# Two graph layers on one core: gathers further ahead, weight loads on another queue, a bias on another engine

## The chip, the cores and the metric

One Trainium2 chip, one core. The metric is the device time of one execution of the whole kernel in microseconds (us). TensorE (PE) does matmuls, VectorE (DVE) and ScalarE (ACT) element-wise work, GpSimd (POOL) issues the indirect DMAs and does a little arithmetic, SyncE (SP) issues the plain DMAs.

## The reference

N = 50000 rows of x with D = 96 columns, E = 25000 edges (src, dst), sorted by dst, 32 edge attributes. All in float32. Cut to what matters:

```python
h = relu(layernorm(x))
a = h;  a = relu(mean_over_edges(a[src], dst) @ Wl1.T + bl1 + a @ Wr1.T)
a = mean_over_edges(a[src], dst) @ Wl2.T + bl2 + a @ Wr2.T
x = x + a
h = relu(layernorm(x))
edge_input = concat([h[src], edge_attr])
messages = gelu(edge_input @ mW1 + mb1) @ mW2 + mb2
gates = sigmoid(gelu(edge_input @ gW1 + gb1) @ gW2 + gb2)
aggregated = segment_sum(messages * gates, dst)
update = gelu(concat([h, aggregated]) @ uW1 + ub1) @ uW2 + ub2
g = h + update
out = x + layernorm(g) * ln_g + ln_b
```

## The kernel before

The work is cut into 49 steps of 1024 rows (8 rows a partition) and, beside them, 49 units of 512 edges (four columns of 128). Four passes run one after the other, with a barrier between; within a pass every engine walks through ticks, and a part with lag k works on unit t - k at tick t (`ticks`, `at_lags`).

A first block (from L229) loads the indices, the weights and the attributes. SyncE issues all of it in order: three index loads, the sorted line, two fill rows, then 21 weight loads (L247), one copy of the attributes (L248), and then eight (EARLY_FILLS) of 25 fills (L226). A fill writes the bias of a layer into the right half of 2000 rows of a table in DRAM, 80 x 25 pieces of 384 bytes. A second block sorts the edges if they aren't sorted (they are, so it only branches). A third block (L424 to L433) has ten small VectorE instructions that number the rows: `half_i` and `row_i` say where the sum of an edge column goes.

Passes 1 to 3 have the same frame. GpSimd gathers the source rows of a unit by four indirect DMAs (`gather`, L477), and later scatters the unit's sums by four more (`scatter`, L482). Between them VectorE, ScalarE and TensorE turn the gathered rows into messages, sum equal destinations by a matmul with a mask (`same`), carry sums over from column to column, and multiply by a weight; a last VectorE instruction writes the unit's result (L638 in pass 1, L920 in pass 2, L1217 in pass 3), on which the scatter waits. Beside it the dense rows flow through SyncE's loads and stores and the same engines.

The order of GpSimd's work is written by hand. Pass 1: `ticks(UNITS, (0, fetch), (8, put))`: fetch(u), then put(u - 8). Pass 2 has lag 7, pass 3 lag 9. A fetch waits until the slot of its rows is free (six slots in pass 1, four in passes 2 and 3), and put(0) waits for all fills of its table: `first` in pass 1, `second` in pass 2, zeros in `third` in pass 3. In pass 1 SyncE's tick is load (x rows), load_line (the sorted destinations, broadcast), two more fills of `first` while there are any, from tick 12 on one fill of `second`, and the store of step t - 6. VectorE's `finish` (L638) waits for the scatter that used its slot of `sums`, four slots in pass 1. Masks are built in pass 1 into `same`, a tile of 196 x 128 columns, which passes 2 and 3 read.

Pass 4 computes the update and the second layernorm. SyncE loads three tiles a step (`before`, `third`, and `both`, twice as wide) and stores one. VectorE's step (L1569 scale, L1530 statistics, L1575 finish, L1539 to L1552 moments, L1522 add) begins with the small `shift` (L1561) of the step before. GpSimd adds ln_b to the x half of `both` (`bias`, L1501, 128 x 768) and takes the power -0.5 of the variance (`root2`, L1509, 128 x 8):

```python
ticks(STEPS, (0, bias), (3, root2))        # GpSimd
at_lags(STEPS, (0, 3, 4, 5), step)         # VectorE: new, old, shifted, last
ticks(STEPS, (1, gelu), (4, normalize2))   # ScalarE
```

The variance of step n goes from VectorE (L1552) to GpSimd (L1509), back to VectorE (L1561), to ScalarE (L1615, normalize2), and to VectorE again (L1569, L1575), whose result is stored.

Of the kernel before, what the change touches and what calls it, by code (L numbers as in the profile page):

```python
# [11 lines left out]
P = 128  # L12
D = 96
# [18 lines left out]
SPARE = 4 * Q  # L32
# [19 lines left out]
EARLY_FILLS = 8  # L52
# [16 lines left out]
def use(n, slots):  # L69
    return n // slots + 1  # L70
# [16 lines left out]
def gnn_kernel(nc, x, src, dst, edge_attr, Wl1t, bl1, Wr1t, Wl2t, bl2, Wr2t, mW1, mb1, mW2, mb2, gW1, gb1, gW2, gb2,  # L87
               uW1, ub1, uW2, ub2, ln_g, ln_b, out):
    ctx = ExitStack()
    with ctx:  # L90
# [137 lines left out]
        with nc.Block() as block:  # L228
            @block.sync  # L229
            def _(sp):  # L230
# [5 lines left out]
                sp.dma_start(fill2[:, :], bl2.broadcast_to([FILL_LINES, D])).then_inc(s_fill_rows, 16)  # L236
                loads = [(wr1[:, :], Wr1t), (wl1[0:D, 0:D], Wl1t), (wl1[D:W, 0:D], bl1),
# [10 lines left out]
                sp.dma_start(attr_sorted.rearrange("(p a) n -> p (a n)", p=P),  # L248
                             edge_attr.rearrange("(p a) n -> p (a n)", p=P)).then_inc(s_attr, 16)
# [162 lines left out]
        with nc.Block() as block:  # L412
            @block.vector
            def _(dve):
                step = [0]

                def done(instruction):
                    step[0] += 1
                    instruction.then_inc(row_step, 1)
                    dve.wait_ge(row_step, step[0])  # L420

                a, b, c = scr

                done(nc.vector.tensor_copy(dst_f[:, :], dst_i[:, :]))  # L424
                done(nc.vector.tensor_tensor(a[:, :], dst_i[:, :], next_i[:, :], ALU.not_equal))
                done(nc.vector.tensor_scalar(b[:, :], dst_f[:, :], float(N), None, ALU.is_lt))
                done(nc.vector.tensor_tensor(a[:, :], a[:, :], b[:, :], ALU.mult))
                done(nc.vector.tensor_copy(c[:, :], row_i[:, :]))
                done(nc.vector.tensor_tensor(b[:, :], dst_f[:, :], c[:, :], ALU.subtract))
                done(nc.vector.tensor_tensor(b[:, :], b[:, :], a[:, :], ALU.mult))  # L430
                done(nc.vector.tensor_tensor(b[:, :], b[:, :], c[:, :], ALU.add))
                done(nc.vector.tensor_copy(row_i[:, :], b[:, :]))
                done(nc.vector.tensor_scalar(half_i[:, :], b[:, :], 2.0, 1.0, ALU.mult, ALU.add))  # L433

# [81 lines left out]
        def first_pass():  # L516
# [9 lines left out]
            sums = piece(work, 4, Q * D)  # L526
# [3 lines left out]
            gathered = [sem(f"a_gathered{s}") for s in range(6)]  # L530
            stored = [sem(f"a_stored{s}") for s in range(3)]
            scattered = [sem(f"a_scattered{s}") for s in range(4)]
# [20 lines left out]
            with nc.Block() as block:  # L553
                @block.sync
                def _(sp):
# [38 lines left out]
                def _(pool):  # L594
                    def fetch(u):
                        s = u % 6
                        if u >= 6:
                            pool.wait_ge(msgs_done, u - 5)
                        gather(pool, u, by_tile(edge_rows[:, s, :]), x, gathered[s])

                    def put(u):
                        if u == 0:
# [3 lines left out]
                                by_tile(sums[:, u % 4, :]), scattered[u % 4])  # L606

                    ticks(UNITS, (0, fetch), (8, put))
                    for s in range(4):
                        pool.wait_ge(scattered[s], 16 * Q * len(range(s, UNITS, 4)))  # L610

                @block.vector
                def _(dve):
                    nc.vector.memset(line[:, 0, 0:1], -1)

# [6 lines left out]
                    def stats_of_edges(u):  # L622
                        dve.wait_ge(gathered[u % 6], 16 * Q * use(u, 6))
                        for k in range(Q):
                            last = nc.vector.bn_stats(bn[:, u % 2, T + k, :], edge_rows[:, u % 6, k * D:(k + 1) * D])
                        last.then_inc(stats_done, 1)
# [6 lines left out]
                    def finish(u):  # L633
                        s = u % 4
                        dve.wait_ge(inverted, u + 1)
                        if u >= 4:
                            dve.wait_ge(scattered[s], 16 * Q * (u // 4))
# [71 lines left out]
                def _(act):  # L709
# [18 lines left out]
                    def rectify(u):  # L728
# [3 lines left out]
                        for k in range(Q):  # L732
                            last = nc.scalar.activation(msgs[:, s, k, 0:D], edge_rows[:, u % 6, k * D:(k + 1) * D],
# [81 lines left out]
        def second_pass():  # L815
# [27 lines left out]
            with nc.Block() as block:  # L843
# [38 lines left out]
                def _(pool):  # L882
# [13 lines left out]
                    ticks(UNITS, (0, fetch), (7, put))  # L896
# [135 lines left out]
        def third_pass():  # L1032
# [49 lines left out]
            with nc.Block() as block:  # L1082
# [41 lines left out]
                def _(pool):  # L1124
# [12 lines left out]
                    ticks(UNITS, (0, fetch), (9, put))  # L1137
# [290 lines left out]
        def fourth_pass():  # L1428
# [5 lines left out]
            hid_rows = piece(of_masks, 3, T * D)  # L1434
            agg_rows = piece(of_masks, 3, T * D)
            biased_rows = piece(of_masks, 7, T * D)
# [6 lines left out]
            hid_in = [sem(f"u_hid{s}") for s in range(3)]  # L1443
            agg_in = [sem(f"u_agg{s}") for s in range(3)]
# [265 lines left out]
```

## Time and profile before

| | us |
|---|---|
| median of 3 runs (lowest, highest) | 2079.59 (2076.51, 2081.99) |
| the profiled execution, its own time | 2078.01 |
| its span, first to last instruction | 2076.4 |
| busy: PE, DVE, ACT, POOL | 1561.9, 1131.7, 1004.0, 1374.6 |
| mean granted TensorE clock | 0.856 |

A row of a timeline gives the start in us from the span's start, the time in us, the engine, the line, the operation, what it writes and reads, how many were merged, and in brackets the idle time of that engine ahead of it with what ended it.
### The profile page before, as it was taken

How to read it: one execution, taken by the hardware profiler on the slowest of the kernel's cores; microseconds unless marked ns; L12 is line 12 of the kernel's file. 1: busy time of each engine (PE TensorE's matmuls, PEld its weight loads, DVE VectorE, ACT ScalarE, POOL GpSimd, SP SyncE). 2: the span in 40 equal slices, each digit the busy share in tenths (PEclk: the TensorE clock that was granted, in tenths of full speed). 3: DMA queues.
4: the chain of work that ended last, by engine and by line, in shares of the span. 5: the costliest groups of instructions: out<-in, count | busy, mean ns of one | idle time of the engine just before them, and what ended most of it. 6: DMA issues, size and time to landing. Idle time of an engine off the chain costs nothing. (4 is left out here: it accounts for less than half of the span.)

```text
span 2076.4 us, 30521 instructions
## 1 busy us (share of the span) xinstructions
PE 1561.9 (75%) x9094; PEld 1236.5 (60%) x9094; DVE 1131.7 (55%) x4673; ACT 1004.0 (48%) x2550; POOL 1374.6 (66%) x1288
## 2 busy tenths in 40 slices
PE   0567777777748777887674799998899857878785
PEld 0356665666636666675553477777777736656564
DVE  0455556555613222233221688787777528787886
ACT  0355656565622222232220588887787524454454
POOL 0617777777767777777776567777777745555553
PEclk9778878888868888898886799999998978888887
DMA  7996877854429999996662688888777467777773
GB/s 196 243 249 181 219 209 210 217 154 140 113 67 289 280 283 285 309 304 198 209 190 60 207 272 256 272 273 267 257 261 256 152 227 257 250 262 240 256 263 108
DMA packets 371978, 464.19 MB, mean 224 GB/s; under 512 B 258292, under 2 KB 284148, under 8 KB 371752
## 3 DMA queue, kind: packets, MB, share of 16 engines
q1 hardware_dynamic: 327912, 385.10, 61.6%
q0 software_dynamic: 43904, 77.15, 13.2%
q8 instruction: 75, 1.23, 0.2%
q14 instruction: 87, 0.71, 0.1%
HBM read 260.42 MB, written 205.01 MB: 224 GB/s over the span
## 5 line engine op out<-in xcount | busy, mean ns | idle before, releaser
L451 PE MATMUL psum<-ones,ident 128*128 128x512 f32 x468 | 235.2, 646 | 132.6 <-PEq L412 49.4
L477 POOL DMA_INDIRECT work<-in_x,src_i x196 | 195.2, 996 | 111.4 <-issue 111.1
L482 POOL DMA_INDIRECT first<-work,half_i x196 | 196.4, 1002 | 103.5 <-issue 58.5
L477 POOL DMA_INDIRECT work<-second,src_i x196 | 193.0, 985 | 86.2 <-issue 57.6
L721 ACT ACTIVATE work<-work,shift,rstd 128x96 f32<-128x96 f32 (+1 forms) x392 | 150.2, 454 | 195.5 <-DVE shift L690 195.5
L477 POOL DMA_INDIRECT work<-first,src_i x196 | 196.6, 1003 | 70.7 <-issue 58.5
L482 POOL DMA_INDIRECT third<-work,row_i x196 | 197.8, 1009 | 59.9 <-issue 56.5
L482 POOL DMA_INDIRECT second<-work,half_i x196 | 197.6, 1008 | 59.7 <-issue 58.8
L451 PEld LDWEIGHTS psum<-ones,ident 128*128 128x128 f32 x468 | 92.5, 210 | 225.3 <-issue 169.6
L1509 POOL TENSOR_TENSOR rstd<-var_eps,minus_half 128x8 f32<-128x8 f32 x49 | 108.7, 2218 | 176.2 <-DVE var_eps L1552 176.2
L470 DVE SCALAR_TENSOR_TENSOR aggs<-follows,aggs,psum 97x128 f32<-97x128 uint8 x585 | 199.0, 340 | 1.2
L968 ACT ACTIVATE work<-psum 128x384 f32<-128x384 f32 (+1 forms) x98 | 45.4, 489 | 240.6 <-DMA second<-work 176.1
L768 PE MATMUL psum<-ident,work 128*96 128x128 f32 (+1 forms) x392 | 68.4, 307 | 112.6 <-ACT work L721 112.6
L1615 ACT ACTIVATE same<-psum,shift,rstd 128x96 f32<-128x96 f32 (+1 forms) x392 | 131.7, 442 | 42.8 <-DVE shift L1561 42.7
L1282 ACT ACTIVATE work<-work,shift,rstd 128x96 f32<-128x96 f32 (+1 forms) x392 | 150.4, 460 | 0.0
L1604 ACT ACTIVATE work<-psum 96x512 f32<-96x512 f32 (+1 forms) x98 | 54.3, 590 | 193.7 <-PE psum L1634 193.7
L999 PEld LDWEIGHTS psum<-wr,work 96*128 96x128 f32 (+1 forms) x784 | 124.5, 226 | 35.8 <-issue 18.0
L1651 PEld LDWEIGHTS psum<-uw,work 97*128 97x128 f32 (+1 forms) x784 | 122.4, 223 | 33.5 <-issue 13.8
L1649 PE MATMUL psum<-same,ident 128*128 128x384 f32 (+1 forms) x196 | 98.0, 586 | 50.5 <-ACT same L1615 49.1
L996 PE MATMUL psum<-work,ident 128*128 128x384 f32 (+1 forms) x196 | 101.8, 608 | 45.1 <-ACT work L968 45.1
L1417 PE MATMUL psum<-uw1n,work 97*128 97x96 f32 (+1 forms) x784 | 114.4, 292 | 21.9 <-ACT work L1294 11.2
L768 PEld LDWEIGHTS psum<-ident,work 128*96 128x96 f32 (+1 forms) x392 | 45.6, 139 | 141.7 <-ACT work L721 135.3
(125 smaller groups left out, 3875.0 us busy)
## 6 DMA issues: line engine op xcount, KB each, us to landing
work<-in_x SPq DMA_DIRECT2D x96, 384.0 KB
work<-first SPq DMA_DIRECT2D x48, 768.0 KB
work<-second SPq DMA_DIRECT2D x48, 768.0 KB
both<-work SPq DMA_DIRECT2D x48, 768.0 KB
same<-both SPq DMA_DIRECT2D x48, 768.0 KB
first<-fill SPq DMA_DIRECT2D x25, 750.0 KB, 10.4
second<-fill SPq DMA_DIRECT2D x25, 750.0 KB
third<-zeros SPq DMA_DIRECT2D x25, 750.0 KB
```

The costliest lines, as they stand in the source:

```text
L451: nc.tensor.matmul(by_tile(bank(7, 512)), ident[:, :], ones[:, :].rearrange("p (a i) -> p a i", a=1).broadcast_to([P, Q, P]), start=True, ...
L470: nc.vector.scalar_tensor_tensor(out=aggs[0:W, s, k * P:(k + 1) * P], in0=follows[0:W, u * Q + k, :], scalar=before, in1=bank(4 + s, 512)[ ...
L477: pool.indirect_dma_start(to[:, k, :], None, table, at).then_inc(done, 16)
L482: pool.indirect_dma_start(table, at, of[:, k, :], None).then_inc(done, 16)
L721: last = nc.scalar.activation(normed[0:p, s, k * D:(k + 1) * D], x_rows[0:p, s4, k * D:(k + 1) * D], ACT.Relu, bias=shift[0:p, s, k:k + 1] ...
L768: last = nc.tensor.transpose(bank(v % 2, 512)[0:D, k * P:k * P + p], normed[0:p, s, (h * H + k) * D:(h * H + k + 1) * D], ident[0:p, 0:p])
L999: last = nc.tensor.matmul(bank(2 + h, 512)[0:p, k * D:(k + 1) * D], cols[0:D, v % 4, k * P:k * P + p], wr2[:, :], start=False, stop=k == H ...
L1282: last = nc.scalar.activation(in_rows[0:p, n % 3, at + D:at + 2 * D], in_rows[0:p, n % 3, at:at + D], ACT.Relu, bias=shift[0:p, s, k:k + 1 ...
L1417: last = nc.tensor.matmul(bank(OUT, 512)[0:p, k * D:(k + 1) * D], row_cols[0:W, h, k * P:k * P + p], uw1n[:, :], start=True, stop=True)
L1509: pool.tensor_tensor(rstd2[:, s, :], var_eps2[:, s, :], minus_half[:, :], ALU.pow)\
L1615: last = nc.scalar.activation(result_rows[0:p, s4, t * D:(t + 1) * D], bank(OUT + (2 * n + h) % OUTS, H * D)[0:p, k * D:(k + 1) * D], ACT. ...
L1651: last = nc.tensor.matmul(to[0:p, k * D:(k + 1) * D], cols[0:W, v % 4, k * P:k * P + p], uw2[:, :], start=False, stop=k == H - 1)
```

## The change

Five edits. (1) The weight and attribute loads are issued by ScalarE, and no fill goes out in the first block: pass 1's SyncE ticks issue all 25 fills of `first`, two a tick in ticks 0 to 12, and those of `second` one tick later. (2) The ten numbering instructions move from a block of their own into pass 1's VectorE part. (3) In pass 1 GpSimd fetches 20 units before put(0) and stays max(20 + u / 2, u + 10) ahead; the gathered rows of units 0 to 27 lie in 14 slots at the end of `same`, whose masks are written later, those of the other units in the six slots of before; `sums` has eight slots. SPARE grows from 16 to 32, more spare rows behind the tables. (4) The lag of put goes from 7 to 5 in pass 2 and from 9 to 8 in pass 3. (5) In pass 4 the bias moves from GpSimd to VectorE, behind the add, at lag 2; the shift goes from the start of the next step to the end of its own; ScalarE's order becomes normalize2, gelu; the two narrow loads have four slots instead of three, the biased rows five instead of seven.

```diff
-SPARE = 4 * Q
+SPARE = 8 * Q
-EARLY_FILLS = 8
+AHEAD = 20
+ROW_SCRATCH = 100
+TAIL_SLOTS = 14
+TAIL_UNITS = 28
...
+            @block.scalar
+            def _(act):
...
-                sp.wait_ge(s_const, 1)
+                act.wait_ge(s_const, 1)
                 for dest, source in loads:
-                    sp.dma_start(dest, source).then_inc(s_weights, 16)
-                sp.dma_start(attr_sorted..., edge_attr...).then_inc(s_attr, 16)
-                sp.wait_ge(s_fill_rows, 32)
-                for c in range(EARLY_FILLS):
-                    fill_half(sp, c, first, fill1, s_filled1)
-                sp.wait_ge(s_line, 16)
+                    act.dma_start(dest, source).then_inc(s_weights, 16)
+                act.dma_start(attr_sorted..., edge_attr...).then_inc(s_attr, 16)
...
-            sums = piece(work, 4, Q * D)
+            sums = piece(work, 8, Q * D)
+            def edge_slot(u):
+                return tail[:, u % TAIL_SLOTS, :] if u < TAIL_UNITS else edge_rows[:, (u - TAIL_UNITS) % 6, :]
...
-                        at = EARLY_FILLS + 2 * n
-                        for c in range(at, min(at + 2, FILLS)):
+                        if n == 0:
+                            sp.wait_ge(s_fill_rows, 32)
+                        for c in range(2 * n, min(2 * n + 2, FILLS)):
                             fill_half(sp, c, first, fill1, s_filled1)
-                        if 0 <= n - 12 < FILLS:
-                            fill_half(sp, n - 12, second, fill2, s_filled2)
+                        if 0 <= n - 13 < FILLS:
+                            fill_half(sp, n - 13, second, fill2, s_filled2)
...
                     def fetch(u):
-                        s = u % 6
-                        if u >= 6:
+                        if TAIL_SLOTS <= u < TAIL_UNITS:
+                            pool.wait_ge(msgs_done, u - TAIL_SLOTS + 1)
+                        if u >= TAIL_UNITS + 6:
                             pool.wait_ge(msgs_done, u - 5)
-                        gather(pool, u, by_tile(edge_rows[:, s, :]), x, gathered[s])
+                        gather(pool, u, by_tile(edge_slot(u)), x, gathered_in(u))
...
-                    ticks(UNITS, (0, fetch), (8, put))
+                    fetched = 0
+                    for u in range(UNITS):
+                        while fetched < min(max(AHEAD + u // 2, u + 10), UNITS):
+                            fetch(fetched)
+                            fetched += 1
+                        put(u)
...
                     nc.vector.memset(line[:, 0, 0:1], -1)
+                    number_rows()
...
-                    ticks(UNITS, (0, fetch), (7, put))
+                    ticks(UNITS, (0, fetch), (5, put))
...
-                    ticks(UNITS, (0, fetch), (9, put))
+                    ticks(UNITS, (0, fetch), (8, put))
...
-                    ticks(STEPS, (0, bias), (3, root2))
+                    ticks(STEPS, (3, root2))
...
+                    def bias(n):
+                        p, s = lines(n), n % 4
+                        dve.wait_ge(loaded[s], arrivals(n, 4))
+                        if n >= 5:
+                            dve.wait_ge(result, n - 4)
+                        v = in_rows[0:p, s, :].rearrange("p (t d) -> p t d", t=T)
+                        nc.vector.tensor_tensor(by_tile(biased_rows[0:p, n % 5, :], T), v[:, :, 0:D],
+                                                per_column(lnb[0:p, :], p, T), ALU.add).then_inc(biased, 1)
...
-                    def step(new, old, shifted, last):
-                        if shifted is not None:
-                            shift2_by(shifted)
+                    def step(new, loading, old, last):
...
                         if new is not None:
                             add(new)
+                        if loading is not None:
+                            bias(loading)
+                        if old is not None:
+                            shift2_by(old)
-                    at_lags(STEPS, (0, 3, 4, 5), step)
+                    at_lags(STEPS, (0, 2, 3, 5), step)
...
-                    ticks(STEPS, (1, gelu), (4, normalize2))
+                    ticks(STEPS, (4, normalize2), (1, gelu))
```

## Rows read from the trace of the kernel before

**Rows 1.** Windows of pass 4: busy us by engine (count), PEclk, DMA share, GB/s.

```profile
1800.00:1900.00 100.00, 79.57 (x394) 59.68 (x393) 79.61 (x216) 49.21 (x130) 52.32 (x26) 0.85 0.77 256
```

**Rows 2.** Timeline of the start: first weight issue, the fills, the first numbering instruction.

```profile
4.12 0.42 SPq L247 DMA_DIRECT2D wr<-in_Wr1t  x1
...
13.12 34.31 SPq L226 DMA_DIRECT2D first<-fill  x8
...
50.50 0.26 DVE L424 CAST dst_f<-dst_i 128x196 f32<-128x196 int32 x1 [45.29 <-PEq L325]
```

**Rows 3.** SyncE's issues in pass 1: the loads that open ticks 1, 6 and 8.

```profile
59.77 5.11 SPq L561 DMA_DIRECT2D work<-in_x  x1
...
109.88 3.99 SPq L561 DMA_DIRECT2D work<-in_x  x1
...
135.81 0.79 SPq L561 DMA_DIRECT2D work<-in_x  x1
```

**Rows 4.** GpSimd's timeline in pass 1: first and 36th gather, first scatter.

```profile
55.32 1.19 POOL L477 DMA_INDIRECT work<-in_x,src_i  x1 [52.00 <-issue]
...
99.86 0.94 POOL L477 DMA_INDIRECT work<-in_x,src_i  x1 [0.30 <-issue]
144.91 1.00 POOL L482 DMA_INDIRECT first<-work,half_i  x1 [44.11 <-DMA first<-fill]
```

**Rows 5.** Pass 2: GpSimd's first gather, first and last unit's scatter; VectorE's results (L920), first to last start.

```profile
621.17 0.99 POOL L477 DMA_INDIRECT work<-first,src_i  x1 [11.23 <-POOLq L108]
...
662.87 1.15 POOL L482 DMA_INDIRECT second<-work,half_i  x1 [0.30 <-issue]
...
1129.79 0.97 POOL L482 DMA_INDIRECT second<-work,half_i  x1 [0.30 <-issue]
...
L920 DVE TENSOR_TENSOR work<-psum,inv_deg x49: 553/558/559, 654.7 to 1116.1; 128x384 f32<-128x384 f32 x49
```

**Rows 6.** Pass 3: GpSimd's first scatter and VectorE's first result; last unit's add; unit 44.

```profile
1206.99 0.94 POOL L477 DMA_INDIRECT work<-second,src_i  x1 [3.76 <-ACT work L1271]
...
1212.14 1.00 POOL L482 DMA_INDIRECT third<-work,row_i  x1 [0.47 <-issue]
...
1210.79 0.56 DVE L1217 COPY work<-psum 128x384 f32<-128x384 f32 x1 [1.69 <-PE psum L1387]
...
1622.77 0.56 DVE L1150 TENSOR_TENSOR work<-work 128x384 f32<-128x384 f32 x1 [0.52 <-DMA work<-second,src_i]
...
1644.89 0.56 DVE L1217 COPY work<-psum 128x384 f32<-128x384 f32 x1 [4.77 <-PE psum L1387]
...
1646.19 0.96 POOL L482 DMA_INDIRECT third<-work,row_i  x1 [0.30 <-issue]
```

**Rows 7.** One step of pass 4: scale, add, power, bias, shift.

```profile
1717.57 0.95 DVE L1569 TENSOR_TENSOR same<-same,lng 128x768 f32<-128x768 f32 x1
...
1721.18 0.95 DVE L1522 TENSOR_TENSOR same<-same 128x768 f32<-128x768 f32 x1
...
1721.35 2.30 POOL L1509 TENSOR_TENSOR rstd<-var_eps,minus_half 128x8 f32<-128x8 f32 x1 [3.73 <-DVE var_eps L1552]
...
1723.62 1.80 POOL L1501 TENSOR_TENSOR same<-same,lnb 128x768 f32<-128x768 f32 x1
...
1723.68 1.77 DVE L1561 SCALAR_TENSOR_TENSOR shift<-total,rstd 128x8 f32<-128x8 f32 x1 [1.54 <-POOL rstd L1509]
```

**Rows 8.** Operations of VectorE and GpSimd that overlap, in pass 4 and in pass 3.

```profile
1963.16 1.65 POOL L1509 TENSOR_TENSOR rstd<-var_eps,minus_half 128x8 f32<-128x8 f32 x1 [3.72 <-DVE var_eps L1552]
...
1963.36 0.96 DVE L1522 TENSOR_TENSOR same<-same 128x768 f32<-128x768 f32 x1 [0.28 <-issue]
...
1158.55 0.55 DVE L1150 TENSOR_TENSOR work<-work 128x384 f32<-128x384 f32 x1
1159.02 0.95 DVE L1163 TENSOR_TENSOR work<-work 128x768 f32<-128x768 f32 x1
...
1158.62 1.31 POOL L477 DMA_INDIRECT work<-second,src_i  x1 [0.30 <-issue]
```

More of the change, by code:

```diff
@@ L411, in gnn_kernel @@
         row_step = sem("row_step")
[L412 to L433, printed above, removed]
         def rows_of(table, n, a, b, lo=0, hi=D):
@@ L525, in first_pass, with gathered_in, gathered_count @@
             line = piece(work, 3, 4 + Q * P).bitcast(INT32)
-            sums = piece(work, 4, Q * D)
+            sums = piece(work, 8, Q * D)
+            tail = same[:, :, :].rearrange("p e i -> p (e i)")[:, EP - TAIL_SLOTS * Q * D:EP]\
+                .rearrange("p (s n) -> p s n", s=TAIL_SLOTS)
+            assert (TAIL_UNITS + 6) * Q * P < EP - TAIL_SLOTS * Q * D and TAIL_UNITS % TAIL_SLOTS == 0
+            def edge_slot(u):
+                return tail[:, u % TAIL_SLOTS, :] if u < TAIL_UNITS else edge_rows[:, (u - TAIL_UNITS) % 6, :]
+            def gathered_in(u):
+                return gathered[u % TAIL_SLOTS if u < TAIL_UNITS else TAIL_SLOTS + (u - TAIL_UNITS) % 6]
+            def gathered_count(u):
+                return 16 * Q * (u // TAIL_SLOTS + 1 if u < TAIL_UNITS else (u - TAIL_UNITS) // 6 + 1)
             loaded = [sem(f"a_loaded{s}") for s in range(4)]
             line_in = [sem(f"a_line{s}") for s in range(3)]
-            gathered = [sem(f"a_gathered{s}") for s in range(6)]
+            gathered = [sem(f"a_gathered{s}") for s in range(TAIL_SLOTS + 6)]
             stored = [sem(f"a_stored{s}") for s in range(3)]
-            scattered = [sem(f"a_scattered{s}") for s in range(4)]
+            scattered = [sem(f"a_scattered{s}") for s in range(8)]
             stats_done = sem("a_stats")
@@ L605, in put @@
                         scatter(pool, u, first.rearrange("r (h d) -> (r h) d", h=2), half_i,
-                                by_tile(sums[:, u % 4, :]), scattered[u % 4])
-                    ticks(UNITS, (0, fetch), (8, put))
-                    for s in range(4):
-                        pool.wait_ge(scattered[s], 16 * Q * len(range(s, UNITS, 4)))
+                                by_tile(sums[:, u % 8, :]), scattered[u % 8])
+                    fetched = 0
[4 more added lines that the diff above has]
+                        put(u)
+                    for s in range(8):
+                        pool.wait_ge(scattered[s], 16 * Q * len(range(s, UNITS, 8)))
                 @block.vector
@@ L614, in _, with number_rows, done @@
                     nc.vector.memset(line[:, 0, 0:1], -1)
+                    def number_rows():
+                        step = [0]
+                        def done(instruction):
+                            step[0] += 1
+                            instruction.then_inc(row_step, 1)
+                            dve.wait_ge(row_step, step[0])
+                        a, b, c = [same[:, k:k + 2, :].rearrange("p e i -> p (e i)")[:, 0:EDGE_TILES]
+                                           for k in range(ROW_SCRATCH, ROW_SCRATCH + 6, 2)]
+                        done(nc.vector.tensor_copy(dst_f[:, :], dst_i[:, :]))
+                        done(nc.vector.tensor_tensor(a[:, :], dst_i[:, :], next_i[:, :], ALU.not_equal))
+                        done(nc.vector.tensor_scalar(b[:, :], dst_f[:, :], float(N), None, ALU.is_lt))
+                        done(nc.vector.tensor_tensor(a[:, :], a[:, :], b[:, :], ALU.mult))
+                        done(nc.vector.tensor_copy(c[:, :], row_i[:, :]))
+                        done(nc.vector.tensor_tensor(b[:, :], dst_f[:, :], c[:, :], ALU.subtract))
+                        done(nc.vector.tensor_tensor(b[:, :], b[:, :], a[:, :], ALU.mult))
+                        done(nc.vector.tensor_tensor(b[:, :], b[:, :], c[:, :], ALU.add))
+                        done(nc.vector.tensor_copy(row_i[:, :], b[:, :]))
+                        done(nc.vector.tensor_scalar(half_i[:, :], b[:, :], 2.0, 1.0, ALU.mult, ALU.add))
+                    number_rows()
                     def stats_of_rows(n):
@@ L732, in rectify @@
                         for k in range(Q):
[L733 removed]
+                            last = nc.scalar.activation(msgs[:, s, k, 0:D], edge_slot(u)[:, k * D:(k + 1) * D],
                                                         ACT.Relu, bias=shift[:, s, T + k:T + k + 1],
@@ L1442, in fourth_pass @@
             loaded = [sem(f"u_loaded{s}") for s in range(4)]
-            hid_in = [sem(f"u_hid{s}") for s in range(3)]
-            agg_in = [sem(f"u_agg{s}") for s in range(3)]
+            hid_in = [sem(f"u_hid{s}") for s in range(4)]
+            agg_in = [sem(f"u_agg{s}") for s in range(4)]
             stored = [sem(f"u_stored{s}") for s in range(4)]
```

53 lines of the change are left out of this document (23 added, 30 removed).

## The prediction

> **What bounds the kernel now.** I read the engine-by-slice table first, then the chain of waits, then the timeline of each queue at the places where the chain changes hands. Passes 1 to 3 are bound by the number of instructions that GpSimd issues. Each pass has 196 gathers and 196 scatters, and between the first scatter of pass 1 and the last nothing else sets the pace: the stretch runs from 144.91 to 609.94 (the next pass's first gather less the idle time before it), with 40 units of four gathers and 49 units of four scatters, 356 instructions in 465.0 us, 1.306 us each [rows 4, 5]. The other engines finish their part of a unit well before its scatter goes out. So an edit helps passes 1 to 3 only if GpSimd starts earlier, idles less or has fewer instructions; none is removed here.
>
> Pass 1 has two holes. GpSimd's first gather comes at 55.32, because SyncE spends 34.3 us on issuing eight fills inside the first block. And it stops at 100.8, 36 gathers in, until the last of 25 fills lands at 144.6: 44.1 us [rows 2, 4]. Pass 4 is bound by a loop between VectorE and GpSimd: scale, statistics and moments on VectorE up to the add (3.61 us), the power on GpSimd, which starts 0.17 us after the add does and takes 2.30 us, and then the small shift, which takes 1.77 us because it runs beside GpSimd's 1.80 us bias. That is 7.80 us a step, and 42 steps of 49 keep this beat [rows 7].
>
> **Start and pass 1.** The 22 weight and attribute issues take 9.0 us on SyncE (4.12 to 13.12), 0.41 us each [rows 2]. No row shows a DMA issued by ScalarE; I take the same price, and bound it from both sides by starting it at 0 or at 4.12: the block then ends at 9 to 13, say 11. From the last fill issue (47.43) to the row numbering 3.1 us pass, and from there 4.8 us to the first gather, 3.4 us of it the ten numbering instructions that now run inside pass 1, beside the gathers [rows 2, 4]. They delay VectorE's first masks by 3.4 us; the cover is the 40 and more us for which GpSimd waits for fills anyway. First gather: 11 + 3.1 + 1.4 = 15.5, 40 us earlier.
>
> The fills do not come 40 us earlier. All 25 now go out two a tick. A tick without a store took 10.0 us (59.77 to 109.88, five ticks), one with a store 13.0 us (109.88 to 135.81, two) [rows 3]. After the change: six ticks of 10 from 15 to 75, six of 13 to 153, the last issue 2 us later, and 7 us for landing (the tick at 135.81 issued the last fill at about 137.6, and GpSimd was let go at 144.6 [rows 3, 4]). That is 162. All ticks at 10.0 give 144; gathers in the ticks with stores, where none ran before, could add 1 to 2 us a tick, 174. I take 162 because both kinds of tick are measured.
>
> By then GpSimd has issued 80 gathers, not 36: 80 x 1.25 = 100 us from 15.5, done at 116; slots 14 to 19 wait for messages that are long finished. It then idles 46 us, as before. What is left is 392 - 80 = 312 instructions, 312 x 1.306 = 407.5, so the pass's last scatter is out at 570 against 609.9: **-40** (bounds -28 and -58). For the first twenty units a put has only half a fetch between it and the next, a beat of 7.8 us; the other engines must keep it. Eight results are ready when the fills land (eight slots of sums), and this backlog covers them even at 9 us a unit. The deeper fetch limit removes no instruction; its gain is only that work is moved into the wait.
>
> **Pass 2, scatters two ticks sooner.** GpSimd does not idle once between 621.17 and its last scatter, so nothing can be gained from the order. The first scatter went out at 662.87, after 32 gathers; now it stands behind 24, at 621.2 + 30.4 = 651.6, while the first result is ready at 654.7 + 0.6 = 655.3 [rows 5]. **+4** of new idle time, with all later instructions queued behind that wait. At the tail the last gather is two units' scatters later relative to the scatters, 10.2 us; the last result was ready at 1116.7 for the scatter at 1129.79 [rows 5], 13 us, so this just fits. Bounds 0 and +8 (the tail's margin used up).
>
> **Pass 3, one tick sooner.** GpSimd now meets the first scatter after gather 8, at 1203.2, and the result is ready at 1211.35; before it idled 3.76 + 0.47 us here [rows 6]: +4 to +5. At the tail VectorE's step 48 waits for the last gather, which moves by about 9.5 us (one unit of scatters and the new idle). The result of unit 44 was ready at 1645.45 for a scatter at 1646.19, 0.7 us to spare; it becomes about 1655, the scatter's turn 1650.8: +4. Sum **+9**, bounds 0 (results that come sooner than the gathers let me think) and +12.
>
> **Pass 4, the bias moved.** GpSimd loses 1.80 us a step, VectorE gains an operation of the form of the scale beside it, 0.87 us from start to start, and the shift falls to its own length. What decides is whether the power, which waits for the add, must also wait for the bias right behind it. The power took 1.65 us when it started before the add, and the add beside it took its usual 0.96; it took 2.30 when the add was already running. So the add delays the power's start by 0.65, and a running power delays nothing [rows 7, 8]. And at 1158.55 in pass 3 two VectorE operations with two SBUF inputs each follow one another while GpSimd issues a gather: the gather took 1.31 us, 0.36 over its usual 0.95; it waited for the first (over at 0.48), not for the second (over at 1.35) [rows 8]. So the power slips in between, the bias is hidden beside it, and the loop is 3.61 + 0.17 + 2.30 + 0.03 + 0.08 = 6.20 us. At that beat two more limits stand just below: DMA was busy 0.77 of 7.8 us = 6.0 us a step, TensorE 0.80 of it = 6.2 us at a granted clock of 0.85 [rows 1]. Three limits within 0.2 us don't interlock without loss; I take 6.6 (bounds 6.2 and 7.1). 42 x (7.80 - 6.6) = 50, less 2 us for two tail steps that now carry a bias: **-48** (bounds -65 and -27). The fourth slots for loads are paid for by two fewer bias slots and cost nothing; ScalarE's new order is hidden, it is busy half the time.
>
> The Trainium skill, page "SBUF — State Buffer", section "Who interferes with whom", speaks against this: an operation of VectorE with two SBUF inputs and a reading GpSimd instruction block each other, the first to start keeping the pair for its whole instruction. With the add and the bias back to back the sum would then be that of the first rival below.
>
> **Sum.** -40 + 4 + 9 - 48 = -75 on the profiled run of 2078.0 (span 2076.4), so 2003; the median of the three runs is 1.6 above the profiled one: **2005**. Chance 0.50.
>
> **Rivals.**
> - The power waits for add and bias, or the bias waits for the power. Loop 6.20 + 0.87 = 7.07, pass 4 gives -31 + 2 = -29, total 2024. For it: the shift's 1.77 us beside GpSimd's bias. Against: rows 8. Chance 0.20.
> - Pass 4 reaches its loop of 6.2 and the sooner scatters cost nothing, because results come earlier once GpSimd is less ahead: -40 - 65 = -105, 1975. Chance 0.15. For it: the loop alone gives 6.2, and both other limits stand at or below it; against: TensorE at 0.85 has nothing to spare there.
> - The fills take all that was moved: 16 us a tick with stores and gathers, release at 181, pass 1 gives -21, total 2024. The change then does not do what it says, gather while fills land for profit. Chance 0.09.
> - Slower. In pass 2, while fills and loads fill the DMA queues, each scatter must wait for its own result. The result needs the gather issued two ticks (20.8 us) ahead of it; the first took 14.1 us from its fourth gather's last issue (641.2) to 655.3 [rows 5]. Beyond 20.8 every us is paid in each of some 25 units of that stretch; it takes 24 us, 10 more than measured, to make +80 and 2085. Chance 0.03.
> - All gains fail together, no change: 0.03.
>
> About 0.3% is what a measurement of this kernel can tell from no change. Faster by more 0.94, same 0.03, slower 0.03. The range takes in the second rival most of the way and both that end at 2024, with the fills at their upper bound: 1968 to 2042.
>
> **What would show it.** First gather near 15; fills released near 162, with about 46 us of idle before the first scatter; pass 1's last scatter near 570. One idle of 4 us before pass 2's first scatter and none in its middle. 8 us before pass 3's first scatter, one gap near unit 44. In pass 4 the shift at 0.17 us, the power still at 2.30 and the step at 6.2 to 7; a power of 3.2 us shows the first rival. Wrong would be: gaps before most scatters of pass 2, a step of 7.8 in pass 4, or a release later than 175.

## The result, and the profile after

The changed kernel took **1977.48 us** (median of 4 runs, 1969.73 to 1978.58) against 2078.25 for the kernel before on the same chip (2076.51 to 2081.99): ratio **0.9497**, 95% interval 0.9479 to 0.9515. The quotient of the two medians is 0.9515, at the upper end of that interval. The prediction was 2005, its range 1968 to 2042. The profiled execution took 1977.26 us, its span 1975.7. One execution of a later experiment (three edits, twenty-two ahead) took 2860.56 us where its five others took 1919 to 1926, and its ratio leaves it out.

The table follows the span of one profiled execution of each kernel through the stages, read from GpSimd's rows: each pass runs from its first gather to the end of its last scatter, the last one from there to the end of the span.

| stage | before, us | after, us | change | forecast |
|---|---|---|---|---|
| start and pass 1, end of last scatter | 609.9 | 562.5 | -47.5 | -40 |
| barrier | 11.2 | 11.4 | +0.1 | 0 |
| pass 2 | 513.4 | 515.8 | +2.4 | +4 |
| barrier | 7.6 | 6.9 | -0.7 | 0 |
| pass 3 | 529.3 | 544.9 | +15.7 | +9 |
| pass 4 | 405.0 | 334.3 | -70.7 | -48 |
| sum | 2076.4 | 1975.7 | -100.7 | -75 |

**Start and pass 1.** GpSimd's timeline in the changed kernel, the rows that answer to [rows 4]:

```profile
18.59 1.19 POOL L457 DMA_INDIRECT same<-in_x,src_i  x1 [15.29 <-issue]
...
154.70 1.07 POOL L462 DMA_INDIRECT first<-work,half_i  x1 [34.13 <-DMA first<-fill]
```

SyncE's issues in pass 1 of the changed kernel, the loads that open ticks 1, 6 and 12 and the last fill, which answer to [rows 3]:

```profile
25.18 3.33 SPq L555 DMA_DIRECT2D work<-in_x  x1
...
73.80 3.52 SPq L555 DMA_DIRECT2D work<-in_x  x1
...
144.85 1.47 SPq L555 DMA_DIRECT2D work<-in_x  x1
...
147.32 0.57 SPq L229 DMA_DIRECT2D first<-fill  x1
```

The first gather starts 37 us sooner than before. A tick without a store took 9.7 us (25.18 to 73.80, five ticks) and one with a store 11.8 (73.80 to 144.85, six). All 80 gathers that run ahead are done at 120.6, GpSimd then idles 34.1 us, and the first scatter goes out at 154.70. Before it went out at 144.91 [rows 4]: it is now 9.8 us later, and the pass still ends 47.5 us sooner, because 44 more gathers lie ahead of it (44 x 1.306 = 57.5).

**Pass 2 and pass 3.** GpSimd's timeline of the changed kernel: the first scatter of pass 2, the first of pass 3, and the three units of pass 3's tail whose first scatter had to wait. They answer to [rows 5] and [rows 6]:

```profile
608.41 1.52 POOL L462 DMA_INDIRECT second<-work,half_i  x1 [3.95 <-DVE work L945]
...
1165.30 0.99 POOL L462 DMA_INDIRECT third<-work,row_i  x1 [8.91 <-DVE work L1242]
...
1597.32 0.97 POOL L462 DMA_INDIRECT third<-work,row_i  x1 [2.63 <-DVE work L1242]
...
1608.08 0.96 POOL L462 DMA_INDIRECT third<-work,row_i  x1 [5.97 <-DVE work L1242]
...
1616.28 0.97 POOL L462 DMA_INDIRECT third<-work,row_i  x1 [3.41 <-DVE work L1242]
```

Each bracket is time in which GpSimd waited for a result of VectorE. Pass 2 has one such gap. Pass 3 has 8.9 us ahead of its first scatter, where 3.8 stood before [rows 6] on the gather in front of it, and three gaps of 12.0 us together at units 42 to 44, where there was none.

**Pass 4.** One window of 100 us of the changed kernel (columns as in [rows 1]), then one step on VectorE and GpSimd, which answers to [rows 7]:

```profile
1800.00:1900.00 100.00, 84.05 (x489) 63.70 (x487) 88.99 (x292) 59.08 (x164) 36.60 (x16) 0.98 0.95 318
```

```profile
1713.11 0.95 DVE L1595 TENSOR_TENSOR same<-same,lng 128x768 f32<-128x768 f32 x1
...
1716.74 0.95 DVE L1538 TENSOR_TENSOR same<-same 128x768 f32<-128x768 f32 x1
1717.61 0.95 DVE L1548 TENSOR_TENSOR same<-same,lnb 128x768 f32<-128x768 f32 x1
1719.22 0.17 DVE L1587 SCALAR_TENSOR_TENSOR shift<-total,rstd 128x8 f32<-128x8 f32 x1 [0.65 <-POOL rstd L1525]
1719.30 0.95 DVE L1595 TENSOR_TENSOR same<-same,lng 128x768 f32<-128x768 f32 x1
...
1716.90 2.28 POOL L1525 TENSOR_TENSOR rstd<-var_eps,minus_half 128x8 f32<-128x8 f32 x1 [3.91 <-DVE var_eps L1578]
```

From scale to scale (1713.11 to 1719.30) a step takes 6.19 us, where it took 7.80. The power still takes 2.28 and ends at 1719.18; VectorE is done with the bias at 1718.56, waits 0.65 us for the power, and the shift is back to 0.17 us. The granted clock is 0.98 in place of 0.85.

### The profile page after: what moved, and what is told of

It is laid out like the page before. It is cut to its first block and busy times, and to the rows that moved or that the text cites. A ratio compares the mean times of both kernels' runs of the same rounds, so it can differ in the third digit from the quotient of the medians.

```text
span 1975.7 us, 30510 instructions
## 1 busy us (share of the span) xinstructions
PE 1510.4 (76%) x9094; PEld 1208.5 (61%) x9094; DVE 1098.5 (56%) x4722; ACT 1009.4 (51%) x2550; POOL 1289.2 (65%) x1239
## 5 line engine op out<-in xcount | busy, mean ns | idle before, releaser
L431 PE MATMUL psum<-ones,ident 128*128 128x512 f32 x468 | 227.2, 628 | 89.6 <-PEq L111 35.0
L937 DVE TENSOR_TENSOR work<-work 128x384 f32<-128x384 f32 x49 | 27.5, 560 | 372.3 <-DMA work<-first,src_i 372.3
L1009 PE MATMUL psum<-ident,work 128*96 128x128 f32 (+1 forms) x392 | 72.0, 333 | 115.6 <-DVE work L931 113.9
L793 PE MATMUL psum<-ident,work 128*96 128x128 f32 (+1 forms) x392 | 67.8, 311 | 110.5 <-ACT work L746 110.5
L457 POOL DMA_INDIRECT same<-in_x,src_i x112 | 111.1, 992 | 49.1 <-issue 48.5
L1024 PEld LDWEIGHTS psum<-wr,work 96*128 96x128 f32 (+1 forms) x784 | 120.5, 220 | 35.6 <-issue 17.9
L1009 PEld LDWEIGHTS psum<-ident,work 128*96 128x96 f32 (+1 forms) x392 | 50.4, 149 | 136.0 <-DVE work L931 129.8
L793 PEld LDWEIGHTS psum<-ident,work 128*96 128x96 f32 (+1 forms) x392 | 46.9, 141 | 137.0 <-ACT work L746 126.3
L1679 PEld LDWEIGHTS psum<-uw,work 97*128 97x128 f32 (+1 forms) x784 | 104.8, 195 | 27.3 <-issue 2.6
```

The lines of the kernel that those rows point to most:

```text
L431: nc.tensor.matmul(by_tile(bank(7, 512)), ident[:, :], ones[:, :].rearrange("p (a i) -> p a i", a=1).broadcast_to([P, Q, P]), start=True, ...
L457: pool.indirect_dma_start(to[:, k, :], None, table, at).then_inc(done, 16)
L793: last = nc.tensor.transpose(bank(v % 2, 512)[0:D, k * P:k * P + p], normed[0:p, s, (h * H + k) * D:(h * H + k + 1) * D], ident[0:p, 0:p])
L1009: last = nc.tensor.transpose(bank(v % 2, 512)[0:D, k * P:k * P + p], in_rows[0:p, s, at:at + D], ident[0:p, 0:p])
L1024: last = nc.tensor.matmul(bank(2 + h, 512)[0:p, k * D:(k + 1) * D], cols[0:D, v % 4, k * P:k * P + p], wr2[:, :], start=False, stop=k == H ...
```

## The experiments

Ten kernels ran, each beside runs of the kernel before on its own chip. "At 2079.6" is the ratio times the median of before that the case began with, so that rows can be compared; the intervals are 4 to 7 us wide to either side, and a difference of two rows carries both, some 5 to 10 us: the -3 is no difference, the two -13 are just clear of it.

| kernel | median, us | ratio to before (95%) | at 2079.6 | against the change |
|---|---|---|---|---|
| the change | 1977.5 | 0.9497 (0.9479 to 0.9515) | 1975.0 | |
| only pass 4 changed | 2009.6 | 0.9654 (0.9624 to 0.9684) | 2007.6 | +33 |
| only start and pass 1 changed | 2033.7 | 0.9776 (0.9744 to 0.9807) | 2033.0 | +58 |
| bias back on GpSimd | 2049.9 | 0.9854 (0.9822 to 0.9887) | 2049.2 | +74 |
| statistics split | 1940.7 | 0.9339 (0.9314 to 0.9363) | 1942.1 | -33 |
| ten ahead | 2022.2 | 0.9707 (0.9679 to 0.9735) | 2018.7 | +44 |
| twenty-six ahead | 1964.2 | 0.9435 (0.9408 to 0.9462) | 1962.1 | -13 |
| pass 3 lag 9 | 1963.1 | 0.9434 (0.9406 to 0.9461) | 1961.9 | -13 |
| pass 2 lag 7 | 1973.5 | 0.9481 (0.9457 to 0.9505) | 1971.7 | -3 |
| three edits, 24 ahead | 1906.7 | 0.9158 (0.9134 to 0.9181) | 1904.5 | -70 |
| three edits, 22 ahead | 1923.6 | 0.9240 (0.9215 to 0.9265) | 1921.5 | -54 |

### Only pass 4 changed

The kernel before, with the changed kernel's fourth pass in place of its own:

```
-ticks(STEPS, (0, bias), (3, root2))       # GpSimd
+ticks(STEPS, (3, root2))
...
-at_lags(STEPS, (0, 3, 4, 5), step)        # VectorE: bias behind the add
+at_lags(STEPS, (0, 2, 3, 5), step)
```

> The kernel before with the changed fourth pass alone (bias and add on VectorE, power on GpSimd, four buffers for the two sides of the add). Theory: the whole 70.7 us that pass 4 gained come from within the pass, whatever ran ahead of it; step 6.19 us, pass 334 us, kernel 2006 to 2014 us. Rival: part of pass 4's gain comes from how pass 3 now ends (its last scatters sooner or later beside the first loads) or from the granted clock (0.98 in place of 0.85); then the step is over 6.4 us and the kernel takes more than 2018.

Measured 0.9654, that is -72 us of the -105 of the whole change (both from the column at 2079.6): the theory holds. The step is 6.19 us here too (powers at 1763.82 and 1770.01), and from the pass's clearing of its bias row (1695.21) to the end of the span 327.3 us pass, 326.5 in the changed kernel (1649.22 to 1975.7). The profiled execution's span, 2022.5, lies above the median; the surplus is ahead of pass 4.

### Only start and pass 1 changed

The changed kernel with passes 2 to 4 of before (lags 7 and 9, bias on GpSimd).

> The changed kernel with passes 2, 3 and 4 as before, so that only the start and pass 1 are changed. Theory: pass 1's last scatter ends at 562 us as in the changed kernel, against 609.9 before, and all of the 47.5 us reach the end: kernel 2028 to 2035 us. Rival: the gain is partly lost again at the barrier (the second fill and pass 1's stores finish later than the scatters) and passes 2 to 4 are slower beside what is left of them; then the kernel takes 2040 or more.

Measured 0.9776, -47 us; pass 1's last scatter ended at 562.35 and pass 2 began at 573.71, as in the changed kernel. All of pass 1's gain reaches the end. -47 and -72 make -119, while the change as a whole gave -105: the 14 us between, known to some 10, agree with what passes 2 and 3 lost.

### Bias back on GpSimd

```
-ticks(STEPS, (3, root2))
+ticks(STEPS, (3, root2), (2, bias))       # GpSimd; the bias leaves VectorE
```

> The changed kernel with the last pass's bias back on GpSimd, right behind the power, and all else as changed (order on VectorE, four buffers). Theory: the bias took GpSimd 1.80 us and VectorE's shift took 1.77 in place of 0.17 beside it, so the step gets longer by about 1.6 us of VectorE's time less the 0.96 of the bias that leaves it: 6.8 to 7.8 us a step, kernel 2010 to 2060. Rival: the gain of pass 4 came from the two more buffers and from the order of VectorE's work, and the bias's engine makes no difference: step 6.2 to 6.4, kernel 1977 to 1990.

Measured 0.9854, 74 us more than the change, at the upper end of what the theory gave; the rival falls. The window and one step of this kernel:

```profile
1800.00:1900.00 100.00, 79.61 (x382) 58.45 (x381) 80.88 (x221) 47.21 (x130) 51.60 (x26) 0.83 0.76 250
```

```profile
1766.43 2.30 POOL L1525 TENSOR_TENSOR rstd<-var_eps,minus_half 128x8 f32<-128x8 f32 x1 [3.73 <-DVE var_eps L1577]
1768.70 1.81 POOL L1534 TENSOR_TENSOR same<-same,lnb 128x768 f32<-128x768 f32 x1
1774.23 2.30 POOL L1525 TENSOR_TENSOR rstd<-var_eps,minus_half 128x8 f32<-128x8 f32 x1 [3.73 <-DVE var_eps L1577]
...
1768.76 1.77 DVE L1586 SCALAR_TENSOR_TENSOR shift<-total,rstd 128x8 f32<-128x8 f32 x1 [1.54 <-POOL rstd L1525]
```

The step is 7.80 us again (1766.43 to 1774.23), with the shift at 1.77 beside GpSimd's bias. The order of VectorE's other work and the four load buffers, which this kernel keeps, bring nothing by themselves. That the bias stands beside the shift is the whole cost: 1.77 in place of 0.17 makes 1.60 us, and the step is 1.61 longer than 6.19.

### Statistics split

This is the experiment on the limit that holds the 6.19 us. The step's statistics are the same instructions in two halves; the first half of the next step is put behind the moments, so that the power can start before the add:

```
 moments2(2, old)
+if loading is not None:
+    stats2(loading, 0)                     # half 0 of the next step, from PSUM
 if new is not None:
     add(new)
...
-stats2(old)
+stats2(old, 1)
```

> The changed kernel with bn_stats of the first half of a step moved behind the moments of the step before it, ahead of the add, in pass 4 (the same instructions in another order on VectorE). What it tells is which limit holds the 6.19 us step. Theory: GpSimd's power starts while VectorE reads PSUM in bn_stats, takes 1.65 us in place of 2.29, the shift no longer waits 0.65 us for it, and the step falls to the next limit, DMA at a busy share of 0.96 already: 5.9 to 6.0 us, the pass 9 to 13 us shorter, kernel 1964 to 1969. Rival: DMA or TensorE holds the step already at 6.19; the wait for the power goes and another wait of the same length takes its place, kernel within 3 us of 1977.

Measured 0.9339: 33 us less than the change, three times what the theory gave. The windows and one step of this kernel (in a window's row VectorE's busy time is the third):

```profile
1700.00:1800.00 100.00, 91.23 (x556) 70.51 (x555) 99.39 (x330) 67.59 (x187) 29.44 (x18) 1.00 1.00 362
1800.00:1900.00 100.00, 90.40 (x550) 69.76 (x548) 99.35 (x336) 66.87 (x184) 30.81 (x19) 1.00 1.01 364
```

```profile
1800.67 0.75 DVE L1555 BATCH_NORM_STATS2 bn<-psum 128x6 f32<-128x96 f32 x4
1801.34 0.94 DVE L1538 TENSOR_TENSOR same<-same 128x768 f32<-128x768 f32 x1
1802.19 0.95 DVE L1548 TENSOR_TENSOR same<-same,lnb 128x768 f32<-128x768 f32 x1
1803.06 0.16 DVE L1587 SCALAR_TENSOR_TENSOR shift<-total,rstd 128x8 f32<-128x8 f32 x1
...
1806.10 0.75 DVE L1555 BATCH_NORM_STATS2 bn<-psum 128x6 f32<-128x96 f32 x4
...
1800.83 1.64 POOL L1525 TENSOR_TENSOR rstd<-var_eps,minus_half 128x8 f32<-128x8 f32 x1 [3.80 <-DVE var_eps L1578]
```

The power starts in the statistics, takes 1.64 and is over at 1802.47, before the shift's turn; the shift waits for nothing. The step is 5.43 us (1800.67 to 1806.10) and VectorE is 99% busy: **VectorE is the limit now, neither DMA nor TensorE**: DMA's share is 1.00 too, but no wait of VectorE is left that could be put down to it. I had read DMA's busy share of 0.96 as a limit. It was not one: the bytes of a step are 319 GB/s x 6.19 us = 1.97 MB in the changed kernel and 363 x 5.43 = 1.97 MB here, yet the same bytes kept the DMA engines busy 5.9 us of a step there and 5.4 us here (share times step), as 6.0 us before.

The add starts 0.51 us into the power and takes its usual 0.94, and the power its usual 1.64. This is what the prediction read from [rows 8] and here it holds throughout: the 49 powers take 1.64 to 1.68 us, and the 45 adds that start inside one take 0.94.

### Ten, twenty-six, twenty-four and twenty-two units ahead

```
-AHEAD = 20
+AHEAD = 9          # and 26; 24 and 22 in the two kernels with three edits
```

> The changed kernel with ten units gathered ahead of the first scatter in place of twenty (AHEAD = 9, and the loop then keeps ten ahead). Theory: while the fills land GpSimd has nothing but gathers to do, so each gather taken out of that time stands behind it: 10 units x 4 gathers x 1.306 us = 52 us; GpSimd idles some 86 us ahead of its first scatter, pass 1 ends near 614 us, and the kernel takes 2025 to 2032 us. Rival: the gain of pass 1 is its earlier start and the fills' earlier end alone (first gather 18.6 against 55.3, last fill 147 against 189), and the gathers made ahead are given back later, since VectorE or the scatters set the pace; then pass 1 ends within 15 us of 562 and the time is 1977 to 1992.

> The changed kernel with twenty-six units gathered ahead in place of twenty. Theory: 34.1 us of GpSimd's time ahead of the first scatter are idle, and 24 more gathers at 1.306 us take 31.3 of them; pass 1 ends near 531 us and the kernel takes 1944 to 1950 us. Rival A: the gathers from unit 14 on wait for their buffers (for the messages of unit u - 14), and ScalarE's messages wait for sums that can't be scattered yet: the last of the gathers then go out only behind the first scatters, and at most half of the 31 us comes, 1960 to 1970. Rival B: more gathers beside the fills delay the last fill by what they bring (24 x 32 KB), and the first scatter comes 3 to 10 us later: 1950 to 1957.

GpSimd's timeline with ten units ahead: the first scatter.

```profile
158.54 1.00 POOL L462 DMA_INDIRECT first<-work,half_i  x1 [88.83 <-DMA first<-fill]
```

With ten ahead pass 1 ended at 615.3, 52.9 us later than with twenty, and even 5.4 later than in the kernel before, although the first gather started 36 us sooner. So the earlier start alone is worth nothing: it ends in an idle time of 88.8 us. The fills, of which none goes out in the first block now, let GpSimd go 13.6 us later than before (158.54 against 144.91). The last of them was issued at 147.32 in the changed kernel and at 137.64 before; the "147 against 189" of the rival above is a misreading. The gain is the number of gathers that are moved into the wait for the fills, each at its 1.3 us. At the end of the kernel 44 us are left, which agrees with the 48 by which the spans of the profiled executions differ (2024.0 and 1975.7); the 2022.2 lies just under the 2025 to 2032 of the theory.

Whether twenty ahead needs edits (1) and (2) at all is not shown, as no run leaves them out. An estimate from the rows: the 80 gathers took 102.0 us (18.59 to 120.57); started at 55.32, as before, they would be done at 157.3, only 2.6 us behind the first scatter's 154.70.

With twenty-six ahead, 13 us came instead of 31. GpSimd's timeline of that kernel, the first gathers of the units that waited, then the first scatter:

```profile
139.37 0.94 POOL L457 DMA_INDIRECT same<-in_x,src_i  x1 [2.87 <-ACT msgs L758]
...
150.05 0.94 POOL L457 DMA_INDIRECT same<-in_x,src_i  x1 [6.01 <-ACT msgs L758]
...
161.44 0.94 POOL L457 DMA_INDIRECT same<-in_x,src_i  x1 [6.70 <-ACT msgs L758]
166.43 1.00 POOL L462 DMA_INDIRECT first<-work,half_i  x1 [0.30 <-issue]
```

Units 23 to 25 wait for messages of 14 units back, at about one tick of ScalarE each, and the scatters stand behind them in GpSimd's queue: the first goes out at 166.4, 11.7 us later. That is the wait of rival A and its price, but not its whole account: it starts at unit 23 and not 14, and these gathers still go out ahead of the first scatter. Rival B falls: the last fill was issued at 150.88, and with ten ahead, 64 gathers fewer, at 151.05.

### Pass 3 lag 9, pass 2 lag 7

```
-ticks(UNITS, (0, fetch), (8, put))        # pass 3
+ticks(UNITS, (0, fetch), (9, put))
```

```
-ticks(UNITS, (0, fetch), (5, put))        # pass 2
+ticks(UNITS, (0, fetch), (7, put))
```

> The changed kernel with pass 3's scatters nine units behind their gathers again, as before. Theory: of pass 3's 544.9 us against 529.3 before, all 15.7 come from the sooner scatter: gaps on GpSimd at units 0 to 4 (25.2 us against 20.9) and at units 42 to 44 (12.0 against none). So pass 3 goes back to 529 to 534 us, GpSimd runs without a gap at units 42 to 44, and the kernel ends 11 to 16 us sooner, at 1962 to 1966. Rival: the longer pass 3 is the work of something else in the change (where the buffers lie, SPARE's size, the bank of scatters), and then the pass stays at 543 to 547 us and the time at 1975 to 1980.

> The changed kernel with pass 2's scatters seven units behind their gathers again. Theory: pass 2 took 515.8 us against 513.4 because of one gap of 3.9 us on GpSimd ahead of its first scatter, so with lag 7 the gap goes, the pass takes 512 to 514 us, and the kernel ends 2 to 4 us sooner. Rival: the sooner scatter takes as much off the pass's tail as it costs at its head, as only five scatters are left behind the last gather; then the pass is within 1 us of 515.8 and the time does not change.

With lag 9 in pass 3 the kernel is 13 us faster and the pass takes 535.1 us (1096.51 to 1631.62), so the sooner scatter was a loss, as forecast. GpSimd's timeline there: the first scatter, and the only gap left in the tail.

```profile
1165.83 0.99 POOL L462 DMA_INDIRECT third<-work,row_i  x1 [0.46 <-issue]
...
1606.46 0.96 POOL L462 DMA_INDIRECT third<-work,row_i  x1 [1.90 <-DVE work L1242]
```

The pass is 5.9 us longer than before all the same, and my 529 to 534 missed by 1. Its gaps are as before but for the 1.9 us shown; its gathers and scatters took 396.3 us of busy time against 391.0, and the same edit in the kernel with only pass 1 changed gave 534.0 with 392.5 busy and 5.2 us of gaps in the tail. The pass varies from one execution to the next, as all traces together show: with lag 9 it took 528.4 to 538.6 us (six traces, the kernel before among them, mean 533.0), with lag 8 it took 537.2 to 544.9 (six, mean 541.1). So the sooner scatter costs about 8 us, and the 15.7 of the table set a short execution of before against the longest of all.

With lag 7 in pass 2 the gap ahead of the first scatter is gone (617.62, 0.30 idle), and the pass takes 515.8 us, exactly what it took with the gap; the kernel is the same within its interval. The forecast of 512 to 514 missed, and taken alone this run speaks for the rival. The gathers and scatters were busy 396.8 us there against 393.2, which takes up the 3.9 us. All traces together lean the other way: lag 7 took 513.4 to 515.8 us (four, mean 514.1), lag 5 took 513.5 to 518.6 (eight, mean 516.3). A cost of 2 us is likely, and not settled.

### Three edits together

Statistics split, lag 9 in pass 3, twenty-four or twenty-two ahead.

> The changed kernel with three edits together: bn_stats split in pass 4 (as in the run that split it), pass 3's scatters nine units behind, and twenty-four units gathered ahead in pass 1. Theory, from the single runs: pass 4's step stays at 5.43 us (38 us less than in the changed kernel), pass 3 is 8 to 12 us shorter. With twenty-six ahead the last gathers waited for ScalarE's messages (unit u waits for the messages of unit u - 14) and the first scatter came at 166.4 us in place of 154.7; with twenty-four the last wait ends near 155 us, so the first scatter comes at 157 to 160 and 16 gathers x 1.306 = 21 us less stand behind it: pass 1 ends at 543 to 549 us in place of 562. Kernel 1908 to 1922 us. Rival: from unit 22 on each unit's gathers wait one tick of ScalarE whatever stands behind them, the first scatter comes at 163 or later, and pass 1 ends at 550 us or more: 1922 to 1932.

> As the kernel with three edits, but with twenty-two units gathered ahead. Theory: these two more units (8 gathers, 10.4 us) find their messages done, nothing waits, the first scatter stays at 154 to 157 us, and pass 1 ends 10 us sooner than with twenty, at 551 to 554 us; kernel 1916 to 1928 us, 4 to 10 us more than with twenty-four. Rival: what is gathered ahead of twenty is given back by later waits for messages in the middle of the pass (5.5 us at 307 us in the run with twenty-six), and the two kernels agree within 3 us.

With twenty-four: ratio **0.9158**, so 0.9158 / 0.9497 = 0.964 of the changed kernel, worked out over the kernel before since the two did not run side by side. That beats both kernels. GpSimd's timeline of the two, first scatter with twenty-four and with twenty-two:

```profile
158.82 1.00 POOL L462 DMA_INDIRECT first<-work,half_i  x1 [16.04 <-DMA first<-fill]
```

```profile
159.29 1.25 POOL L462 DMA_INDIRECT first<-work,half_i  x1 [27.07 <-DMA first<-fill]
```

Only twenty-four waits for messages, once and 0.47 us, and pass 1 ends at 547.2 and 557.0: 9.8 us apart, for 8 gathers x 1.306 = 10.4. Both first scatters come over 4 us later than in the changed kernel (other traces with twenty ahead have 155.9 to 157.7); so twenty-two missed its 154 to 157 and its 551 to 554, while twenty-four came in as forecast, its time 1 us under the range. Over the whole span the two profiled executions are 7.4 us apart (1914.9 and 1922.3). The medians are 17 apart, where 4 to 10 were forecast; the profiled execution with twenty-four was the slowest of six, 9.8 us above its median, and no faster one was traced.

## Why the prediction was right, and where it was off

- **What bounds passes 1 to 3** held: GpSimd's issues at 1.306 us each. In the changed kernel 312 instructions from 154.70 to 562.45 make 1.307. With ten ahead pass 1 gained nothing.
- **Start.** First gather 15.5 forecast, 18.59 measured. The price of an issue on ScalarE, taken from SyncE's rows, was right (0.42 us). The rest of the block was underestimated by 3 us, and it cost nothing, as GpSimd idled 34 us afterwards.
- **Fills.** The step that failed in size is "six of 13 to 153": a tick with a store took 11.8, and the release came at 154.7 for 162. The 13.0 rested on two ticks of [rows 3]. That is the 7.5 us by which pass 1 beat its term. Gathers beside the fills (third rival) did not hurt: with 40 of them the release came at 158.54, with 80 at 154.7 to 157.7.
- **Pass 2**: +4 forecast, +2.4 measured, the gap at its place and 3.95 us long.
- **Pass 3**: +9 forecast, +15.7 in this trace and +8 over six traces of either lag, so the term was about right. The mechanism was right too (lag 9 brings 13 us back, 9.8 in the trace). At the start the size was right too: the gaps on GpSimd up to the first scatter are 25.2 us against 20.9, +4.3 for +4 to +5. In the tail the term was one gap of 4 at unit 44; there were three here, at units 42 to 44, of 12.0 us, and in the five other traces with lag 8 two or three, of 5.4 to 9.5 together. The step that failed is "the result of unit 44 ... becomes about 1655": it checked one unit by its slack of 0.7 us, when units 42 and 43, with 7.6 and 3.9 to spare before, had to wait too.
- **Pass 4**: -48 forecast, -70.7 measured, most of the miss. The loop was worked out as 6.20 and is 6.19. What failed is the step behind it: "Three limits within 0.2 us don't interlock without loss; I take 6.6". There were no three limits. Both of the others were busy shares read at the old beat. TensorE's went with the clock: 0.80 x 7.8 = 6.2 us busy at 0.85, then 0.84 x 6.19 = 5.2 at 0.98, and 0.91 x 5.43 = 4.9 at 1.00. DMA's busy time a step fell too, as the split statistics show. Had I taken the loop, the sum would have been -92 and the time 1988.
- **The bias beside the power**: no extra wait, the shift at 0.17, the power at 2.28 to 2.32 in all steps with an add but one. The first rival (7.07 a step, 2024) falls. The second rival had pass 4 right and passes 2 and 3 wrong: they cost 18 us together. Its 1975 is nearest to the time by luck: the fills gave 7.5 us and pass 4 5.7 more than it had.

The one exception shows what the first rival would have looked like. GpSimd's and VectorE's timelines of the changed kernel, where the add has 106 partitions:

```profile
1945.83 3.16 POOL L1525 TENSOR_TENSOR rstd<-var_eps,minus_half 128x8 f32<-128x8 f32 x1 [3.90 <-DVE var_eps L1578]
...
1945.67 0.96 DVE L1538 TENSOR_TENSOR same<-same 106x768 f32<-106x768 f32 x1
1946.55 0.95 DVE L1548 TENSOR_TENSOR same<-same,lnb 128x768 f32<-128x768 f32 x1
1949.02 0.17 DVE L1587 SCALAR_TENSOR_TENSOR shift<-total,rstd 128x8 f32<-128x8 f32 x1 [1.53 <-POOL rstd L1525]
```

The power took 3.16, 0.87 more: it got its turn behind the bias, not before it, and the shift waited 1.53 us. This power starts 7.06 us after the one before it, where the others take 6.19. It is no chance event: all six traces with this order of VectorE have a power of 3.16 at this step, the only one whose add has 106 partitions. Why it happens there was not tried.

The Trainium skill, page "SBUF — State Buffer", section "Who interferes with whom", has the first comer keep the shared pair for its whole instruction. The traces agree in one direction alone. A VectorE operation that already runs does hold up the power (2.28 against 1.64); a power that already runs holds up no VectorE operation (0.94 and 0.95 beside it). The same section says that an instruction of VectorE with at most one SBUF input, outside the two-port modes, does not contend with GpSimd, and the split statistics, read from PSUM, agree: the power starts in them and takes 1.64.

## What to carry to other kernels

A busy share is measured at the beat of the kernel before. DMA's and TensorE's busy times of a step shrank with the step here (6.0 to 5.4 us and 6.2 to 4.9), so a limit is to be taken from a share only where the engine has no idle time that another wait explains; a loop that is worked out from its own rows deserves more trust than a margin laid over it. One pair of traces is a poor measure of a stage that varies: pass 3 gave +15.7 in one pair and +8 over six traces of each kind. When work is moved into a wait, count the instructions that move, not the time at which they start: 36 us of earlier start brought nothing with ten units ahead, and the gain ends where what is moved begins to wait itself (unit 23), since the queue is in order. An order of two engines' instructions can be worth more than their engines: the same statistics in two halves gave 33 us, a third of what the whole change did.

## What was not expected of the hardware

- The granted clock rose with the load: 0.85 at TensorE 80% busy (a step of 7.80 us), 0.98 at 84% (6.19), 1.00 at 91% (5.43), in three kernels with the same matmuls a step; with the bias back on GpSimd it was 0.83 again.
- The DMA engines' busy time for the same 1.97 MB a step depended on the beat: 5.9 us at 319 GB/s, 5.4 at 363.
- Of two VectorE operations back to back, each with two SBUF inputs, a waiting power of GpSimd got in between in all steps but one (2.28 to 2.32 us, once 3.16), and the exception was the same step in six traces.
